# Conv block: 12 of 32 path outputs through ScalarE, four of them summed by accumulating DMAs

### What does this kernel compute?

```python
y = y.reshape(B, P, H_DIM, Hh, Ww)                  # P = 32 paths of 4 channels
y = jnp.einsum('bphxy,pch->bpcxy', y, w3) + b3[None, :, :, None, None]
y = jax.nn.relu(_bn_paths(y, g3, be3))              # folded into path_w and its bias rows
s = jnp.sum(y, axis=1) + x                          # the sum of 32 relus and x
return _bn_nchw(s, g4, be4)
```

### What was edited?

ScalarE takes 12 paths of a chunk and VectorE 20. There are six ScalarE output buffers in place of four; two of them lie in the memory of the activation that the chunks are cut from, where its first chunk's pixels stood, so they are written only once the first loads of pixels have landed. GpSimd issues four accumulating DMAs for a chunk (buffer to buffer, 448 KB each): outputs 0 and 6 are added to the copy of x, output 3 to output 4, output 8 to output 9. It then makes eight additions with its own instructions in place of ten: outputs 1 + 2, then 5, 7, 4, 10, 11, the copy of x, and 9. A ScalarE buffer is free when the DMA or the addition that reads it is done. The first chunk's place in VectorE's order moves by LEAD.

```diff
--- before.py
+++ after.py
@@ -40,13 +40,20 @@
 HALF_BLOCK = BPATHS // 2
 KROWS = 3 * BROWS + 2
 PAIRRING = 4
-N_ACT = 10
+N_ACT = 12
 BY_ACT = [(2 * k + 1) * PATHS // (2 * N_ACT) for k in range(N_ACT)]
 BY_DVE = [p for p in range(PATHS) if p not in BY_ACT]
 N_DVE = PATHS - N_ACT
 HALF_DVE = N_DVE // 2
 ALONE = PATHS - HALF_DVE
-ACTRING = 4
+LEAD = ALONE - N_DVE
+EXTRA = 1
+ACTRING = 6
+TO_X = (0, 6)
+TO_NEXT = (3, 8)
+P_ORDER = (2, 5, 7, 4, 10, 11, "x", 9)
+P_ADDS = len(P_ORDER)
+ACC = 16 * len(TO_X)
 SUMS = 4
 SHIFT = 4
 STATS_AFTER = 5
@@ -103,6 +110,10 @@
             items.append(("act", m, k) if 0 < m < NALL else None)
         else:
             row, at = (m - 2, d + N_DVE - SHIFT) if d < SHIFT else (m - 1, d - SHIFT)
+            if m == 1 and d < SHIFT:
+                row, at = 0, d - SHIFT
+            if row == 0:
+                at += LEAD
             d += 1
             found = [(c, i) for e, c, i in row_items(row) if e == at] if row >= 0 else []
             items.append(("dve", row, at, *found[0]) if found else None)
@@ -112,10 +123,10 @@
 def sums_after(row, at):
 
     if isinstance(row, int) and row == 0:
-        return N_DVE - ALONE + at + 1
+        return EXTRA + at + 1
     if isinstance(row, int) and row == NALL:
-        return row * N_DVE + at // 2 + 1
-    return row * N_DVE + at + 1
+        return EXTRA + ALONE + (row - 1) * N_DVE + at // 2 + 1
+    return EXTRA + ALONE + (row - 1) * N_DVE + at + 1
 
 
 def slot_user(m, pos):
@@ -217,13 +228,17 @@
     wide = HALVES * CHUNK * 4
     path_w = place("path_w", [KROWS, PATHS, CIN], F32R, at=l0_base)
     staged = [[place(f"staged{i}_{g}", [KROWS, CHUNK], F32R,
-                     at=(l0_base + PATHS * CIN * 4 if i < 2 else bufs_at + (SUMS + ACTRING) * wide)
+                     at=(l0_base + PATHS * CIN * 4 if i < 2 else bufs_at + 2 * SUMS * wide)
                      + (i % 2 * BLOCKS + g) * CHUNK * 4)
                for g in range(BLOCKS)] for i in range(SUMS)]
     bufs = [place(f"buf{i}", [PART, HALVES, CHUNK], at=bufs_at + i * wide)
-            for i in range(SUMS + ACTRING)]
+            for i in range(2 * SUMS)]
     assert bufs_at + (len(bufs) + 4) * wide <= l0_end
-    sums, act_out = bufs[:SUMS], bufs[SUMS:]
+    sums = bufs[:SUMS]
+    y2_used = place("y2_used", [PART, BATCH, PIX], at=pad_at[0])
+    act_out = [t[:, :, :] for t in bufs[SUMS:]] + [y2_used[:, b:b + HALVES, 0:CHUNK]
+                                                 for b in range(0, BATCH, HALVES)]
+    assert len(act_out) == ACTRING
     dull = place("dull", [PART, CHUNK], at=l0_base + PATHS * CIN * 4 + 2 * BLOCKS * CHUNK * 4)
     x_again = [place(f"x_again{i}", [PART, HALVES, CHUNK], at=spare[i]) for i in range(2)]
 
@@ -351,6 +366,8 @@
     ones_rows = sem("ones_rows")
     staged_in = [sem(f"staged_in{i}") for i in range(SUMS)]
     x_again_in = [sem(f"x_again_in{i}") for i in range(2)]
+    x_acc = [sem(f"x_acc{i}") for i in range(2)]
+    next_acc = [sem(f"next_acc{i}") for i in range(len(TO_NEXT))]
     z_act_done = sem("z_act_done")
     z_dve_done = sem("z_dve_done")
     dve_read = sem("dve_read")
@@ -521,7 +538,7 @@
                 load_staged(0, b)
             sp.wait_ge(dve_read, sums_after(0, 0))
             load_x(0, 2)
-            sp.wait_ge(pool_added, ACTRING + N_ACT + 1)
+            sp.wait_ge(pool_added, 2 * P_ADDS)
             load_x(0, 3)
 
             def finish(j, b, count, following):
@@ -531,7 +548,7 @@
                              sums[b][:, :, :]).then_inc(s_stored[b], 16)
                 if following:
                     load_staged(j + 1, b)
-                    sp.wait_ge(pool_added, ACTRING + (j * BATCH + b + 2) * N_ACT + 1)
+                    sp.wait_ge(pool_added, (j * BATCH + b + 3) * P_ADDS)
                     load_x(j + 1, b)
 
             with sp.Fori(0, NCH - 1) as j:
@@ -663,7 +680,7 @@
 
         @block.gpsimd
         def _(pool):
-            for free, n in ((y2_split, BATCH), (pool_added, ACTRING + N_ACT), (sum_added, ONE), (out_added, ONE)):
+            for free, n in ((y2_split, BATCH), (pool_added, P_ADDS), (sum_added, ONE), (out_added, ONE)):
                 pool.sem_inc(free, n)
             pool.memset(ident[:, :], 0.0).then_inc(consts_made, 1)
             pool.memset(ones[:, :], 1.0).then_inc(consts_made, 1)
@@ -715,20 +732,51 @@
                 pool.wait_ge(s_stored[b], 16 + 16 * j)
                 pool.wait_ge(s_stats, 2 * HALVES * (n + 1))
                 pool.wait_ge(x_again_in[b % 2], (j * 2 + b // 2 + 1) * 16)
-                for k in range(N_ACT):
-                    pool.wait_ge(act_read, n * N_ACT + k + 1)
-                    if k:
-                        pool.wait_ge(pool_added, ACTRING + n * N_ACT + k)
-                    pool.tensor_tensor(sums[b][:, :, :],
-                                       act_out[(b * N_ACT + k) % ACTRING][:, :, :],
-                                       (sums[b] if k else x_again[b % 2])[:, :, :],
-                                       ALU.add).then_inc(pool_added, 1)
-
-            for b in range(1, BATCH):
-                sum_chunk(0, b)
-            with pool.Fori(1, NCH) as j:
-                for b in range(BATCH):
-                    sum_chunk(j, b)
+                m, acc = j * 2 + b // 2 - (b % 2 == 0), sums[b][:, :, :]
+                added = [0]
+
+                def add(source):
+
+                    first = P_ORDER[added[0]] == P_ORDER[0]
+                    if added[0]:
+                        pool.wait_ge(pool_added, n * P_ADDS + added[0])
+                    pool.tensor_tensor(acc, source, act_out[1] if first else acc, ALU.add)\
+                        .then_inc(pool_added, 1)
+                    added[0] += 1
+
+                def by_dma(target, k, landed):
+
+                    pool.dma_start(target, act_out[k % ACTRING], accum_op=ALU.add)\
+                        .then_inc(landed, 16)
+
+                pool.wait_ge(act_read, n * N_ACT + 1)
+                by_dma(x_again[b % 2][:, :, :], 0, x_acc[b % 2])
+                pool.wait_ge(act_read, n * N_ACT + 3)
+                add(act_out[2])
+                pool.wait_ge(act_read, n * N_ACT + 5)
+                by_dma(act_out[4], 3, next_acc[0])
+                pool.wait_ge(act_read, n * N_ACT + 6)
+                add(act_out[5])
+                pool.wait_ge(act_read, n * N_ACT + 7)
+                pool.wait_ge(x_acc[b % 2], ACC * m + 16)
+                by_dma(x_again[b % 2][:, :, :], 6, x_acc[b % 2])
+                pool.wait_ge(act_read, n * N_ACT + 8)
+                add(act_out[7 % ACTRING])
+                pool.wait_ge(next_acc[0], 16 * n)
+                add(act_out[4])
+                pool.wait_ge(act_read, n * N_ACT + 10)
+                by_dma(act_out[9 % ACTRING], 8, next_acc[1])
+                pool.wait_ge(act_read, n * N_ACT + 11)
+                add(act_out[10 % ACTRING])
+                pool.wait_ge(act_read, n * N_ACT + 12)
+                add(act_out[11 % ACTRING])
+                pool.wait_ge(x_acc[b % 2], ACC * (m + 1))
+                add(x_again[b % 2][:, :, :])
+                pool.wait_ge(next_acc[1], 16 * n)
+                add(act_out[9 % ACTRING])
+
+            for n in range(1, NALL):
+                sum_chunk(n // BATCH, n % BATCH)
 
 
             def add_residual(g):
@@ -842,9 +890,23 @@
                 n = j * BATCH + b
                 for k, p in enumerate(BY_ACT):
                     act.wait_ge(z_act_done, n * N_ACT + k + 1)
-                    act.wait_ge(pool_added, n * N_ACT + k + 1)
+                    c, user = (n, k - ACTRING) if k >= ACTRING else (n - 1, k - ACTRING + N_ACT)
+                    if isinstance(n, int) and n == 1 and k < ACTRING:
+                        if k == SUMS:
+                            for at in range(BATCH):
+                                act.wait_ge(staged_in[at], 16 * 3 * BLOCKS)
+                    elif user in TO_X:
+                        i, m = (b % 2, j * 2 + b // 2) if c is n else \
+                            ((b + 1) % 2, j * 2 + (b + 1) // 2 - 1)
+                        m -= i == 0
+                        act.wait_ge(x_acc[i], ACC * m + 16 * (TO_X.index(user) + 1))
+                    elif user in TO_NEXT:
+                        act.wait_ge(next_acc[TO_NEXT.index(user)], c * 16)
+                    else:
+                        act.wait_ge(pool_added,
+                                    c * P_ADDS + P_ORDER.index(max(user, P_ORDER[0])) + 1)
                     s = 2 * (p % PAIRRING)
-                    A(act_out[(b * N_ACT + k) % ACTRING][:, :, :], ps[:, s:s + 2, 0:CHUNK],
+                    A(act_out[k % ACTRING], ps[:, s:s + 2, 0:CHUNK],
                       ACT.Relu).then_inc(act_read, 1)
                     if k in MOMENTS_AFTER and (not isinstance(n, int) or n >= 3):
                         moment(n - 3, (b - 3) % SUMS, MOMENTS_AFTER.index(k))
@@ -965,7 +1027,7 @@
                 return dve.tensor_copy(dst, src)
 
 
```

(9 more changed lines are left out.)

### Where does the old version spend its time?

How to read it: one execution, slowest core, us unless ns; L and a number is a source line. 1 busy time by engine, 2 the same in 40 slices (tenths; PEclk the granted TensorE clock), 3 DMA queues, 4 the chain that set the end, 5 groups by cost and what they waited for, 6 DMA issues and landing times.

```text
span 2960.9 us, 47058 instructions
## 1 busy us (share of the span) xinstructions
PE 2771.8 (94%) x12823; PEld 2346.5 (79%) x12823; DVE 2235.3 (75%) x3337; ACT 1682.9 (57%) x3092; POOL 1517.1 (51%) x1034
## 2 busy tenths in 40 slices
PE   7998688888888799999999999999999999999997
PEld 3887456556665699999899899989988988999995
DVE  3415799999999577777757777776877785777777
ACT  4313555555553466666656666656666665666665
POOL 3006899999995034445514454442444452344445
PEclk9999688888887899999999999999999999999999
DMA  6000222222222521111331111132111124000000
GB/s 193 0 0 7 57 75 78 65 73 73 71 65 84 202 74 49 43 52 47 106 113 50 56 62 43 56 130 76 63 56 43 43 75 137 26 26 25 31 18 19
DMA packets 127217, 189.90 MB, mean 64 GB/s; under 512 B 23379, under 2 KB 116883, under 8 KB 127123
## 3 DMA queue, kind: packets, MB, share of 16 engines
q1 hardware_dynamic: 127122, 188.75, 20.1%
HBM read 117.99 MB, written 51.38 MB: 57 GB/s over the span
## 4 chain that ended last, share of the span: by engine, by line
PE 75%; issue 11%; DVE 9%; ACT 2%; DMA 1%; SPq 1%; DVEq 1%; POOL 0%; POOLq 0%; ACTq 0%
PE ps L1308 75%; DVE buf L1126 5%; DVE p_lo L1192 1%; DVE p_f L1259 1%; ACT path_w L818 1%; DMA xq_lo<-lo_spill 1%; SPq L459 0%; PE ps L1554 0%; DVEq L1115 0%; DMA x_ring<-in_x 0%; PE ps L1397 0%; POOL o_buf L737 0%; DMA xv_lo<-lo_spill 0%; ACT p_hi L916 0%; ACT xp_f L869 0%
## 5 line engine op out<-in xcount | busy, mean ns | idle before, releaser
L749 POOL TENSOR_TENSOR p_sum<-p_f,p_sum 128x448 f32<-128x448 f32 (+1 forms) x644 | 762.6, 1184 | 676.0 <-DVE p_lo L1192 673.7
L1308 PE MATMUL ps<-staged,path_w 98*128 98x448 f32 x1792 | 562.7, 456 | 106.4 <-DVE buf L1126 76.9
L1126 DVE SCALAR_TENSOR_TENSOR buf<-ps,buf 128x896 f32<-128x896 f32 x625 | 631.8, 1081 | 17.6 <-PE ps L1308 13.1
L1185 DVE TENSOR_TENSOR row_max<-ps,row_max 128x448 f32<-128x448 f32 (+1 forms) x644 | 399.2, 620 | 321.3 <-ACT scores L889 320.8
L1308 PEld LDWEIGHTS ps<-staged,path_w 98*128 98x128 f32 x1792 | 378.8, 232 | 290.1 <-DVE buf L1126 230.8
L916 ACT ACTIVATE p_hi<-p_f 128x448 fp32r<-128x448 f32 (+1 forms) x700 | 404.1, 577 | 334.6 <-PE ps L1308 329.3
L1192 DVE TENSOR_TENSOR p_lo<-p_f,p_hi 128x448 fp32r<-128x448 f32 (+1 forms) x700 | 540.8, 773 | 3.2 <-ACT p_hi L916 1.4
L1308 PE MATMUL ps<-p_hi,v_hi 128*128 128x448 f32 (+1 forms) x1400 | 524.4, 375 | 18.6 <-DVE p_lo L1192 18.1
L722 POOL TENSOR_TENSOR buf<-buf,buf 128x896 f32<-128x896 f32 x243 | 513.5, 2113 | 34.2 <-ACT buf L847 14.4
L1308 PE MATMUL ps<-xq_hi,t_hi 128*128 (+3 forms) x1400 | 528.1, 377 | 1.3 <-DVE t_lo L1174 1.3
L1308 PE MATMUL ps<-p_lo,v_hi 128*128 128x448 f32 (+1 forms) x1400 | 513.4, 367 | 0.0
(11 more groups left out here) (178 smaller groups left out, 2758.0 us busy)
## 6 DMA issues: line engine op xcount, KB each, us to landing
xq_hi<-hi_spill SPq DMA_DIRECT2D x43, 448.0 KB, 3.7
xq_lo<-lo_spill SPq DMA_DIRECT2D x43, 448.0 KB, 4.4
x_ring<-in_x SPq DMA_DIRECT2D x28, 448.0 KB, 4.2
staged<-y_hi SPq DMA_DIRECT2D x224, 56.0 KB, 1.9
x_again<-in_x SPq DMA_DIRECT2D x28, 448.0 KB, 3.4
s_spill<-buf SPq DMA_DIRECT2D x28, 448.0 KB, 3.2
x_res<-s_spill SPq DMA_DIRECT2D x28, 448.0 KB, 4.1
out<-o_buf SPq DMA_DIRECT2D x28, 448.0 KB, 2.9
```

What stands on the lines that cost most here:

```text
L749: pool.tensor_tensor(p_sum[0:m, :], p_f[0:m, i % FRING], (p_f[0:m, 0] if i == 1 else p_sum[0:m, :]), ALU.add)\
L1126: dve.scalar_tensor_tensor(acc, ps[:, s:s + 2, 0:CHUNK], 0.0, acc if i or like else x_again[0][:, :, :], ALU.max, ALU.add).then_inc(dve_re ...
L1185: dve.tensor_tensor(row_max[0:m, :], ps[0:m, i % SRING, 0:CHUNK], scores[0:m, 0] if i == 1 else row_max[0:m, :], ALU.max)\
L1308: return nc.tensor.matmul(out, lhsT, rhs, start=start, stop=stop)
```

### What were the times without the change?

| | |
|---|---|
| median of 3 runs | 2959.35 us |
| the profiled execution's own time | 2962.64 us |
| its span | 2960.9 us |
| mean granted TensorE clock | 0.948 |
| busy share: TensorE, VectorE, ScalarE, GpSimd | 94%, 75%, 57%, 51% |
| DMA queue q1, kind hardware_dynamic | 188.75 MB, 20.1% |

### Did it help?

The kernel now needs 1.6% more time.

The kernel takes 3008.2 us (median of 4 runs, 3006.77 to 3009.78) against 2960.02 us before (4 runs on the same chip, 2955.31 to 2960.9): ratio 1.0162, 95% interval 1.015 to 1.0174. It is 48 us slower. The forecast was 2931 us in a range of 2902 to 2985 us. The profiled execution took 3006.77 us with a span of 3005.0 us.

The account below looks back on a forecast made before the run. After the change GpSimd was taken to bound the kernel, at 17.6 + 3.6 = 21.2 us a chunk. A gain of 1.05 us a chunk, 28 us in all, from 2959 us gave 2931 us, range 2902 to 2985 us.

Parts of the forecast that it names:

- VectorE set the pace before, and two additions fewer would leave it 20.2 us a chunk: VectorE's path sum: 22 additions in 22.25 us a chunk become 20 in about 20.2 us; 54 us could be saved.
- A DMA issue costs GpSimd about 0.9 us: GpSimd's four DMA issues a chunk: an estimate, about twice SyncE's 0.42 us, 3.6 us together; break-even at 1.16 us.
- GpSimd's own work is 21.2 us a chunk: GpSimd in the path sum: eight additions of 2.2 us and four issues, 17.6 + 3.6 = 21.2 us a chunk.
- GpSimd is then the limit: Path sum: GpSimd's 21.2 us sets the chunk, which gains 1.05 us, in all 28 us.
- The waits for landings would mostly be hidden: GpSimd's DMAs: each has one or more additions between its issue and the addition that needs it; no size given.
- The strongest way to the other side: GpSimd needs 24.0 us a chunk, ScalarE's full ring holds TensorE's banks: 3006 us; slower by over 0.2% had chance 0.24.

### Why was the prediction wrong?

The forecast was 2931 us, 28 us faster; the kernel became 48 us slower, 3008.2 against 2960.02 us.

- **VectorE set the pace before, and two additions fewer would leave it 20.2 us a chunk.** This held as far as VectorE's own work goes. An addition stayed at 1081 ns, VectorE made 54 fewer and worked 52 us less in all, and in the middle of the stage it was busy for 20.3 us of each chunk.
- **A DMA issue costs GpSimd about 0.9 us.** This held. The issues took 0.84 to 0.90 us, and 1.22 us for the one whose target lies in a larger tile, together 3.8 us a chunk where 3.6 us were put down.
- **GpSimd's own work is 21.2 us a chunk.** This held too: it was busy 20.6 us a chunk and waited 2.6 us for ScalarE, so that about 0.7 us of the 23.89 us were lost between its own instructions.
- **"GpSimd is then the limit" and sets the chunk at 21.2 us, while TensorE "follows".** This is the step that failed. The sum of an engine's work was taken for its period, as if it could always be kept busy. What set the period was a loop through four engines: GpSimd's last addition of a chunk, VectorE's first reads of it, TensorE's next fills, ScalarE's outputs 6 and 7 with a read for the moments between them, two GpSimd additions, ScalarE's output 10, which needs the buffer that the second of them frees, and four GpSimd additions. Its legs, 9.55 + 4.42 + 1.00 + 8.92 us, make the measured 23.89 us a chunk, 1.64 us above the 22.25 us of before, and 27 chunks of that are 44 us of the 48 us.
- **The waits for landings would mostly be hidden.** They were; next to no idle time of GpSimd ended with a DMA. The Trainium skill, "DMA: Bandwidth & Descriptors", section "Anatomy of one DMA — SWDGE (gpsimd) path", gives a fit of 2.0 us plus bytes / 436e3 for a DMA issued by GpSimd, by which one of 448 KB would be an estimated 3.1 us. This case's accumulating ones took longer, 4.2 to 5.7 us from issue to landing (medians by target, in the middle of the stage), and it did not matter in this kernel. With VectorE's start moved two positions later, landings came into the chain of waits: in the 400 us from 500 to 900 us ScalarE waited 13.3 us for those of the DMAs into the copy of x, and 28.3 us where output 9 was also added before the copy of x.
- **The strongest way to the other side was put at 3006 us, by an issue of 1.6 us or by waits for landings.** The time came out by coincidence, the cause did not: an issue took 0.96 us in the mean. That sentence also had ScalarE's ring of buffers full, and this is right in part. The buffer with the longest wait, that of output 3 (3.6 us a chunk), did not set the pace: freed one addition earlier, it left the kernel at 3011.72 us. The buffer of output 4, for which output 10 waited 1.6 us a chunk, is a member of the loop, and no run changed it alone.

The main cause is the loop, and the runs show it. Without all four DMAs, 3.8 us of GpSimd's work a chunk less, the kernel still took 3003.59 us. Without one early GpSimd addition it took 3009.13 us; without one late addition of the same 2.1 us it took 2957.7 us, 52 us less. And with nothing left out, but VectorE's start on each chunk moved two of its positions later, it took 2969.49 us: the gap to before shrank from 48 to 6 us, from 1.62% to 0.22%. The change had added to the end of a chunk what VectorE's next start waits for: before, the last addition was done within 2.5 us of ScalarE's last output of the chunk, and now four additions, 8.9 us, follow output 10.

What would have told it stood in the source rather than in the busy times. VectorE waits for the last of GpSimd's additions of a chunk at position 7 of the next period of 32. A period of 20.2 us leaves 11 positions, about 7 us, between output 10 at position 28 and that start, and GpSimd needs 8.9 us there. The Trainium skill, "Perfetto Trace Analysis", section "Optimization Strategy", advises to find the gaps of the engine that is to be improved and what blocks it. Here this led to the loop only once the gaps of several engines were followed: GpSimd's were the short ones, 1.67 us, and VectorE's and ScalarE's the long ones, 3.3 and 3.6 us.

What stays open: with the later start and output 9 added before the copy of x the kernel took 2965.87 us, a ratio of 1.0009 (0.9999 to 1.0019) to before, where 2946 us were expected. One of its chunks was 22.29 us, and its chain went partly around the same loop and partly through the landing of an accumulating DMA; no run tells how much each holds. Whether a still later start, a further buffer in place of that of output 4, or reads for the moments moved away from output 7 would bring the split of 12 and 20 below the kernel before was not tried.

### What carries over to other kernels?

Before work is moved to a helper engine, add up not only each engine's work but each loop: from the helper's last instruction of a tile, through whoever waits for it, back to the input that the helper's next instructions need. Work in the row that the next start waits for costs nearly its full length (52 us here for one addition of 2.1 us in each of 27 chunks); the same work where the helper would wait for an input anyway cost nothing. When a consumer waits for the whole of a tile, either shorten what the helper does after its last inputs, or let the consumer start later in the period, which needed no further buffer here and was worth 42 us. Then look again: the next wait may be another one, as the landings were here.

### What did the runs show of the hardware?

- An accumulating DMA of 448 KB from one SBUF buffer to another kept GpSimd for 0.84 to 0.90 us at its issue, and for 1.22 us where the target lies in a larger tile, in two pieces of 1,792 bytes a partition. SyncE's plain loads of the same size landed later beside them, 5.9 us where it had been 3.4 us (medians over the whole kernel). All four DMAs together, with their issues, landings and traffic, were worth about 6 us: without them the kernel took 3003.59 us.
- An addition of 128x896 in float32 took GpSimd 2.1 us, the same with 144 GB/s of DMA traffic beside it as with 72 GB/s before. VectorE needed 1.08 us for one that also applies relu. The Trainium skill, "GPSIMD Engine Reference", section "Engine selection", says that GpSimd is about 2 times slower for operations with two inputs, and the trace agrees with a factor of 1.95, though VectorE's instruction reads one of its inputs from PSUM.
